# Bias of the dense rows added by VectorE instead of a TensorE product, in a graph network of four blocks

## The diff under test

The bias of the dense rows of layers 1 and 2 is no longer a product into the bank. VectorE adds a float32 bias row to the bank and writes all 264 columns to a new tile `q` in SBUF (`shifted`), which frees the bank; the exponential (ScalarE) and the activation (VectorE) read `q`; the copy of the 8 scores is gone, and the score store reads `q` in pieces of 8 floats. `q` holds two groups, and so the addition waits for the score store of two groups before. The stages are set in a new order: in `layer2`, VectorE does weight, addition of half 0, activation of half 1 (of the group before), walk, addition of half 1, total, activation of half 0. A few tiles of `gat` share memory to make room.

```diff
K["onesb"] = sb("onesb", [P, P], BF16)
         for m, w in (("b1", 2 * D), ("cb", GROUP), ("g1", WIDE[0]), ("g2", WIDE[1]), ("g3", WIDE[2])):
             K["bias_" + m] = sb("bias_" + m, [P, w], BF16)
+        for n in range(2):
+            K[f"row_g{n + 1}"] = sb(f"row_g{n + 1}", [P, WIDE[n]])
         K["isq_out"] = sb("isq_out", [P, GROUPS * PER])
         K["whh"] = sb("whh", [D, 3 * D])
         K["wih"] = sb("wih", [D, 3 * D])
...
         lng, lnb, lnbb = sb("lng", [D, 1]), sb("lnb", [D, 1]), sb("lnbb", [D, P])
         b2 = sb("b2", [P, D])
         rows = {"b1": K["b1"]}
-        for m, w in (("cb", D), ("g1", WIDE[0]), ("g2", WIDE[1]), ("g3", WIDE[2])):
+        for m, w in (("cb", D), ("g3", WIDE[2])):
             rows[m] = sb("row_" + m, [P, w])
+        rows["g1"], rows["g2"] = K["row_g1"], K["row_g2"]
         rest = [sb(f"rest{c}", [P, WIDE[0]]) for c in range(2)]
         parts = [sb(f"part{c}", [P, WIDE[0]], BF16) for c in range(3)]
         pt = ctx.enter_context(nc.psum_tensor("ho_pt", [P, 512], F32))
...
 
     def __init__(self, nc, K, n, sb, ps, sem, pP):
         self.K, self.n, self.kb, self.w = K, n, KBS[n], 2 * HEADS[n]
-        self.weight, self.bias = (K["g1d"], K["g2d"])[n], K[f"bias_g{n + 1}"]
+        self.weight, self.bias = (K["g1d"], K["g2d"])[n], K[f"row_g{n + 1}"]
         self.x = sb("hx", [D, RG, self.kb * GROUP])
         self.e, self.h = sb("he", [P, PER, HC]), sb("hh", [P, RG, PER, HC])
-        self.hT, self.sd = sb("hhT", [D, RG, 2, GROUP]), sb("hsd", [P, RG, PER * self.w])
+        self.hT, self.q = sb("hhT", [D, RG, 2, GROUP]), sb("hq", [P, 2, PER, WIDE[n]])
         self.pP, self.pT = pP, ps("hpT", [D, 2, 2 * P])
         self.s_ld = [sem(f"hld{b}") for b in range(RG)]
         self.s_hst, self.s_hTst, self.s_sdst = ([sem(f"{m}{b}") for b in range(RG)] for m in ("hhst", "hhTst", "hsdst"))
-        self.s_mm, self.s_e, self.s_h, self.s_turn, self.s_hT = (sem("h" + m) for m in ("mm", "e", "h", "turn", "hT"))
+        self.s_mm, self.s_q, self.s_e, self.s_h, self.s_turn, self.s_hT = (sem("h" + m) for m in ("mm", "q", "e", "h", "turn", "hT"))
         self.hg, self.sdg = grouped(K["rows"][n + 1]), grouped(K["sd"][n])
 
     def tile(self, half, j, banks):
...
     def store_h(self, sp, i, b):
         sp.wait_ge(self.s_h, tile_upto(i, b, PER - 1))
         sp.dma_start(self.hg[RG * i + b], flat(self.h[:, b])).then_inc(self.s_hst[b], 16)
-        sp.dma_start(self.sdg[RG * i + b], self.sd[:, b]).then_inc(self.s_sdst[b], 16)
+        sp.dma_start(self.sdg[RG * i + b].rearrange("p (j w) -> p j w", j=PER), self.q[:, b % 2, :, HC:]).then_inc(self.s_sdst[b], 16)
 
     def store_hT(self, sp, i, b):
         sp.wait_ge(self.s_hT, half_upto(i, b, 1))
...
         pe.wait_ge(self.s_ld[b], 16 * i + 16)
         for j in range(2):
             t, bank = self.tile(half, j, banks)
-            pe.wait_ge(self.s_h, tile_upto(i, b, t) - len(banks))
-            pe.matmul(bank[:, 0:WIDE[self.n]], self.K["onesb"][:, :], self.bias[:, :], start=True, stop=False)
+            pe.wait_ge(self.s_q, tile_upto(i, b, t) - len(banks))
             for kb in range(self.kb):
                 rhs = self.weight[:, :] if self.n == 0 else self.weight[:, kb, :]
                 at = kb * GROUP + t * P
-                last = pe.matmul(bank[:, 0:WIDE[self.n]], self.x[:, b, at:at + P], rhs, start=False, stop=(kb == self.kb - 1))
+                last = pe.matmul(bank[:, 0:WIDE[self.n]], self.x[:, b, at:at + P], rhs, start=(kb == 0), stop=(kb == self.kb - 1))
             last.then_inc(self.s_mm, 1)
 
-    def exp(self, act, i, b, half, banks):
+    def shifted(self, v, i, b, half, banks):
+        v.wait_ge(self.s_sdst[(b + 2) % RG], 16 * i + (32 if b >= 2 else 16))
+        v.wait_ge(self.s_h, tile_upto(i, b, 2 * half + 1) - 2 * PER)
         for j in range(2):
             t, bank = self.tile(half, j, banks)
-            act.wait_ge(self.s_mm, tile_upto(i, b, t))
+            v.wait_ge(self.s_mm, tile_upto(i, b, t))
+            v.tensor_tensor(self.q[:, b % 2, t, :], bank[:, 0:WIDE[self.n]], self.bias[:, :], ALU.add).then_inc(self.s_q, 1)
+
+    def exp(self, act, i, b, half):
+        for t in (2 * half, 2 * half + 1):
+            act.wait_ge(self.s_q, tile_upto(i, b, t))
             act.wait_ge(self.s_h, tile_upto(i, b, t) - PER)
-            act.activation(self.e[:, t, :], bank[:, 0:HC], ACT.Exp, bias=self.K["neg1"][:, 0:1]).then_inc(self.s_e, 1)
-
-    def elu(self, v, i, b, half, banks):
+            act.activation(self.e[:, t, :], self.q[:, b % 2, t, 0:HC], ACT.Exp, bias=self.K["neg1"][:, 0:1]).then_inc(self.s_e, 1)
+
+    def elu(self, v, i, b, half):
         v.wait_ge(self.s_hst[b], 16 * i + 16)
-        v.wait_ge(self.s_sdst[b], 16 * i + 16)
         v.wait_ge(self.s_turn, half_upto(i, b, half, RG))
-        for j in range(2):
-            t, bank = self.tile(half, j, banks)
+        for t in (2 * half, 2 * half + 1):
             v.wait_ge(self.s_e, tile_upto(i, b, t))
-            v.tensor_copy(self.sd[:, b, t * self.w:(t + 1) * self.w], bank[:, HC:WIDE[self.n]])
-            v.scalar_tensor_tensor(self.h[:, b, t], self.e[:, t, :], 1.0, bank[:, 0:HC], ALU.min, ALU.max).then_inc(self.s_h, 1)
+            v.scalar_tensor_tensor(self.h[:, b, t], self.e[:, t, :], 1.0, self.q[:, b % 2, t, 0:HC], ALU.min, ALU.max).then_inc(self.s_h, 1)
 
     def turn(self, pe, i, b, half):
         pe.wait_ge(self.s_h, tile_upto(i, b, 2 * half + 1))
...
 
     def transfers(self, sp, first, count, at):
         return [(lambda i, b: self.load(sp, i, b), at, 2, first, count, 0),
-                (lambda i, b: self.store_h(sp, i, b), at + 4, 2, first, count, 0),
+                (lambda i, b: self.store_h(sp, i, b), at + 3, 2, first, count, 0),
                 (lambda i, b: self.store_hT(sp, i, b), at + 5, 2, first, count, 0)]
 
     def tensor(self, pe, first, count, at, banks):
         return [[(lambda i, b, half=half: self.product(pe, i, b, half, banks), at + half, 2, first, count, 0) for half in range(2)],
-                [(lambda i, b, half=half: self.turn(pe, i, b, half), at + 1 + half, 2, first, count, 0) for half in range(2)]]
+                [(lambda i, b, half=half: self.turn(pe, i, b, half), at + 2 + half, 2, first, count, 0) for half in range(2)]]
 
     def scalar(self, act, first, count, at, banks):
-        return [[(lambda i, b, half=half: self.exp(act, i, b, half, banks), at + half, 2, first, count, 0) for half in range(2)],
-                [(lambda i, b, half=half: self.take(act, i, b, half), at + 1 + half, 2, first, count, 0) for half in range(2)]]
+        return [[(lambda i, b, half=half: self.exp(act, i, b, half), at + half, 2, first, count, 0) for half in range(2)],
+                [(lambda i, b, half=half: self.take(act, i, b, half), at + 2 + half, 2, first, count, 0) for half in range(2)]]
 
     def vector(self, v, step, first, count, at, banks):
-        return [(lambda i, b, half=half: self.elu(v, i, b, half, banks), at + half, 2, first, count, 0) for half in range(2)]
+        return [[(lambda i, b, half=half: self.shifted(v, i, b, half, banks), at + half, 2, first, count, 0) for half in range(2)],
+                [(lambda i, b, half=half: self.elu(v, i, b, half), at + 1 + half, 2, first, count, 0) for half in range(2)]]
 
     def prime_pe(self, pe):
         pe.sem_inc(self.s_mm, PER * RG)
...
         act.sem_inc(self.s_hT, 2 * RG)
 
     def prime_v(self, v):
-        v.sem_inc(self.s_h, PER * RG)
+        for s in (self.s_q, self.s_h):
+            v.sem_inc(s, PER * RG)
 
 
 class Next:
...
                 N.free(sp)
                 for s in (*s_accst, *s_x3st):
                     sp.sem_inc(s, 16)
-                turns(sp, U, RG, [(load, 0), (store_acc, 1), (store_x3, 5), (lambda i, k: N.store(sp, i, k), 7),
-                                  (lambda i, b: A.load(sp, i, b), AL - 3), (lambda i, b: A.store_h(sp, i, b), AL + 1),
+                turns(sp, U, RG, [(load, 0), (lambda i, b: A.store_h(sp, i, b), AL), (store_acc, 1), (store_x3, 5),
+                                  (lambda i, k: N.store(sp, i, k), 7), (lambda i, b: A.load(sp, i, b), AL - 3),
                                   (lambda i, b: A.store_hT(sp, i, b), AL + 1)],
                       tail=[(U + 1, lambda: load(XI, XK)), (U + 9, lambda: store_x3(XI, XK)), (U + 11, lambda: N.store(sp, XI, XK))])
                 A.landed(sp)
...
                 step(v.memset(acc[:, RG - 1, 1, :], 0.0))
                 prime(v, s_w, s_walk, s_y, s_mv)
                 A.prime_v(v)
-                turns(v, U, RG, [(weight, 0), (lambda i, b: A.elu(v, i, b, 0, (0, 1)), AL - 1), (walk, 1), (total, 3),
-                                 (lambda i, b: A.elu(v, i, b, 1, (0, 1)), AL - 1)], step, 3,
+                turns(v, U, RG, [(weight, 0), (lambda i, b: A.shifted(v, i, b, 0, (0, 1)), AL - 1), (lambda i, b: A.elu(v, i, b, 1), AL), (walk, 1),
```

(27 more changed lines are left out.)

## What the kernel has to compute

```python
def _gat(x, src, dst, W, a_src, a_dst, b, concat):
    h = (x @ W).reshape(n, h_, c_)
    e = (h * a_src).sum(-1)[src] + (h * a_dst).sum(-1)[dst]
    e = jnp.where(e > 0, e, 0.2 * e)
    m = jax.ops.segment_max(e, dst, num_segments=n)
    w = jnp.exp(e - m[dst])
    denom = jax.ops.segment_sum(w, dst, num_segments=n)
    alpha = w / (denom[dst] + 1e-16)
    out = jax.ops.segment_sum(h[src] * alpha[:, :, None], dst, num_segments=n)
    ...
    return out + b
loops = jnp.arange(n, dtype=edge_index.dtype)        # every node also has an edge to itself
...
h = jax.nn.elu(_gat(x, src, dst, W1, as1, ad1, b1, True) + x @ s1W + s1b)
h = jax.nn.elu(_gat(h, src, dst, W2, as2, ad2, b2, True) + h @ s2W + s2b)
h = jax.nn.elu(_gat(h, src, dst, W3, as3, ad3, b3, False) + h @ s3W + s3b)
```

## Baseline

| | |
|---|---|
| time, median of 3 | 7187.42 us (7184.12 to 7189.78) |
| the profiled execution | 7175.28 us |
| its span | 7173.5 us, 114659 instructions |
| mean granted TensorE clock | 0.836 |
| PE, TensorE matmul | 4519.5 us (63%) |
| DVE, VectorE | 3955.9 us (55%) |
| ACT, ScalarE | 3245.7 us (45%) |
| POOL, GpSimd | 4401.0 us (61%) |
| dense rows of layer 1, first to last activation | 2731.6 to 3683.0 us |
| dense rows of layer 2, first to last activation | 3726.9 to 4583.8 us |

### Profiler output for the unedited kernel

One profiled execution on the slowest core, in us unless ns is written; L12 is line 12 of the kernel. 1 busy time (PEld: TensorE's weight loads), 2 busy tenths in 40 slices (PEclk: granted clock), 3 DMA queues, 4 the chain that ended last, 5 costly groups with the idle time before them and its releaser, 6 DMA issues. The chain is left out here.

```text
span 7173.5 us, 114659 instructions
## 1 busy us (share of the span) xinstructions
PE 4519.5 (63%) x20838; PEld 3280.2 (46%) x20838; DVE 3955.9 (55%) x13464; ACT 3245.7 (45%) x8658; POOL 4401.0 (61%) x5237
## 2 busy tenths in 40 slices
PE   1222249993366666777779799866688702666664
PEld 0111124552255555666658588655577601333332
DVE  4444446666588884444443666544777604555554
ACT  0111124447678885555545355433355401444443
POOL 2777777754666653333347466577677675666665
PEclk9999999995577777888889899955899955888887
DMA  5222236437766665666669699854799801333332
GB/s 188 44 44 44 44 67 127 129 128 249 221 191 209 207 208 178 216 217 218 216 215 321 238 355 355 281 161 149 226 298 302 264 11 34 94 91 93 90 93 69
DMA packets 789952, 1235.16 MB, mean 172 GB/s; under 512 B 254262, under 2 KB 398078, under 8 KB 788152
## 3 DMA queue, kind: packets, MB, share of 16 engines
q1 hardware_dynamic: 641608, 1015.13, 42.7%
q0 software_dynamic: 148208, 218.65, 13.4%
HBM read 580.93 MB, written 656.29 MB: 172 GB/s over the span
## 5 line engine op out<-in xcount | busy, mean ns | idle before, releaser
L486 POOL DMA_INDIRECT g_got<-rows,srcb x588 | 608.8, 1035 | 409.6 <-DVE g_diff L2164 238.6
L486 POOL DMA_INDIRECT g_seen<-sd,srcb x588 | 577.4, 982 | 243.7 <-issue 182.1
L486 POOL DMA_INDIRECT g_got<-rows,hidx x588 | 572.8, 974 | 179.2 <-issue 179.2
L2326 PE MATMUL g_pY<-g3w,g_dT 128*128 128x512 f32 (+1 forms) x1568 | 630.9, 562 | 0.0
L486 POOL DMA_INDIRECT l_got<-x,edge_idx x393 | 373.1, 949 | 242.5 <-DVE l_bu L1387 139.4
L2383 ACT ACTIVATE g_heads<-g_pY,g_s 128x128 f32<-128x128 f32 x1176 | 325.4, 375 | 389.5 <-PE g_pY L2326 389.5
L640 PE MATMUL e_psT<-ident,e_acc 128*128 128x128 f32 x196 | 92.8, 474 | 627.3 <-DVE e_acc L595 627.3
L2310 PE MATMUL g_pT<-ident,g_diff 128*128 128x128 f32 x980 | 202.1, 332 | 448.6 <-DVE g_diff L2164 447.6
L2164 DVE TENSOR_TENSOR g_diff<-g_got 128x512 f32<-128x512 f32 (+1 forms) x294 | 176.4, 600 | 551.3 <-DMA g_got<-rows,hidx 548.9
L2326 PEld LDWEIGHTS g_pY<-g3w,g_dT 128*128 128x128 f32 x1568 | 342.7, 225 | 266.5 <-issue 247.2
L486 POOL DMA_INDIRECT e_xs<-in_x,e_slot x392 | 381.4, 973 | 119.5 <-issue 115.5
(11 more groups left out here) (509 smaller groups left out, 15474.4 us busy)
## 6 DMA issues: line engine op xcount, KB each, us to landing
g_pre<-home_pre SPq DMA_DIRECT2D x198, 264.0 KB
rows<-g_h SPq DMA_DIRECT2D x198, 256.0 KB
rows<-l_hh SPq DMA_DIRECT2D x98, 512.0 KB, 3.6
turned<-l_hhT SPq DMA_DIRECT2D x98, 512.0 KB, 4.3
g_hx<-turned SPq DMA_DIRECT2D x98, 512.0 KB
rows<-g_hh SPq DMA_DIRECT2D x98, 512.0 KB
turned<-g_hhT SPq DMA_DIRECT2D x98, 512.0 KB, 4.6
accd<-g_acc SPq DMA_DIRECT2D x196, 256.0 KB
```

Source lines behind the costliest of these rows:

```text
L486: return pool.indirect_dma_start(dst, None, table, bass.IndirectOffsetOnAxis(idx, 0))
L2326: last = pe.matmul(to, dT[:, k % 2, kb, t * P:(t + 1) * P], rhs, start=(kb == 0), stop=(kb == KB - 1))
```

## Timing with the edit

Run time went up by 9.7%.

The changed kernel takes 7878.19 us (median of 4, 7872.65 to 7894.75) beside 7187.14 us for the kernel before in the same rounds: 1.0965 of it, 95% interval 1.0948 to 1.0983. It is 691 us slower.

What follows compares the result with a forecast made beforehand. It took TensorE and VectorE together to bound the first layer's dense rows, as a loop of in-order waits, and TensorE alone the second's. Sum: 7187 + 127 + 40 - 15, about 7340 us, range 7225 to 7460.

Steps and rivals of the forecast that it cites:

- +167 us on the first layer's dense rows: Dense rows of layer 1: +127 us for late transposes of half 0 and +40 us for TensorE's lower clock.
- The step that failed: Second layer's dense rows: TensorE alone bounds, -43 us for the bias products, of which only a third, -15 us, was expected.
- The reason given there, the score store: Second layer: the addition waits for the small store of two groups ago, now in four times as many pieces, transfers busy.
- the saving of 43 us: Second layer's dense rows: one bias product less per tile, 0.44 us per group over 98 groups, -43 us.
- the path: First layer: half 0's transposes wait for addition (0.41), totals (2.30) and two activations (0.82 us), starting 1.5 us later.
- +127 us on that: First layer: transposes 1.5 us later, half 0 saves 0.22, leaving 1.3 us in each of 98 rounds.
- +40 on a lower clock: First layer: a second gap in TensorE's work leaves it longer at the 1.2 GHz level, +40 us.
- the forecast's own rival for this layer: TensorE stays at 2.4 GHz, first layer's loop under 10 us, both layers save 0.11 us per tile: about 7140 us; faster 0.13.

## Looking back

### Why the prediction was wrong

The forecast was slower, at 7340 us, with 7225 to 7460 as its range. The kernel is slower, but at 7878 us: +691 us instead of +153. That it is slower was forecast for another reason: the forecast put +167 us on the first layer's dense rows and -15 on the second's, and they measured +34 and +652.

**The main cause was not in the forecast.** In the second layer's dense rows, SyncE issues stores and loads from one list in order. The change put the store of group g's rows one place earlier, ahead of the load of group g + 2. It also put VectorE's activation of g's second half behind the addition for group g + 1, which waits for the products of g + 1. So SyncE stood at the store for 8.4 us per group (387.9 us in 46 groups; before, 61.1 us in 48), each load went out only when TensorE had already worked through the first half of the group ahead of it, and TensorE waited 507 us in all for its input. A group took 10.7 us by itself where it had taken 5.0. With the store's place alone put back (one digit) the kernel took 7304.5 us: 574 of the 691 us. With the store left and the activation put ahead of the addition it took 7424.55 us. The kernel before with only the store moved early took 7270.06 us, +80. Most of the loss needs both halves of the loop.

**The step that failed** was the one that priced the second layer at -15 us. It argued from a full TensorE and busy transfers (457 of 460 us, share 1.01) and looked for what might keep the saving from showing. It never followed SyncE's list: which wait stands ahead of the load, and what that wait now stands behind. A stretch that is bound by an engine before stays bound by it only as long as its inputs are issued early. Measured: +295 us by itself and +357 beside the edges, where the forecast had -15 for both. Part of it is clock: with the waits TensorE's granted clock in the second layer by itself fell from 1.00 to 0.81, and its work per group rose from about 4.9 to 6.3 us though a product per tile was gone. The forecast looked for a lower clock in the first layer only.

**The reason given there, the score store, did not show.** The forecast held that the addition's wait for the score store, four times as many pieces, would eat most of the saving of 43 us. With the scores packed into one piece per partition, and the wait moved to four groups before, the kernel took 7856.51 us in a single execution where the changed one took 7878.19; with the store's place put back as well, 7296.75 against 7304.5, no difference beyond the intervals. Both packed kernels give VectorE one more addition of 0.17 us per tile. A wait of 2.2 us per group for that store did show once the main loop was broken, but it ran beside the loads' wait and cost nothing of its own. The Trainium skill, DMA: Bandwidth & Descriptors, "Why small descriptors are slow (HBM only)", gives each piece a fixed cost. No run here measured that cost by itself. In the traces the store in four times the pieces kept SyncE for 0.56 us instead of 0.33, and the time did not show it.

**The first layer: the path was right, the size was not.** A round there has two halves of dense rows beside VectorE's walk (the running sum) and its total. The forecast said that the transposes of half 0 would wait for addition, total and activation, 3.5 us after half 1's products (0.41 + 2.30 + 0.82). They did: 3204.49 to 3207.95. It then put +127 us on that and +40 on a lower clock. Measured: +34 us, 985.1 against 951.4. The clock went the other way. Where the round had one gap of 2.3 us, the granted clock was 0.85 over the stretch; with two gaps of 2.0 and 1.7 us it was 0.94. TensorE's work from the walk to the end of half 1's products took 2.54 us (3201.95 to 3204.49) where it had taken 4.4, with two bias products and at a granted 0.61. TensorE's busy time per round fell from 7.5 to 6.4 us (691.32 / 900 x 9.71, 599.11 / 940 x 10.05), and the rounds came out at 10.05 us instead of 9.71. This came close to the forecast's own rival for this layer, full clock in spite of the late transposes and a round under 10 us. The second gap is also not where the forecast had it: TensorE stopped ahead of another product, which writes a bank that the total reads and so waits until the total has signalled its sums (154 us in 92 rounds), and most of the transposes' delay lay in the shadow of that wait.

**In the first layer the order was the cost, not the addition.** With the store's place put back and the total ahead of the addition again in the first layer, the kernel took 7126.22 us, 0.9912 of before. Layer 1 took 815.9 us with the additions in it, 135 below before. How much of that comes from the bias, and how much from the other moves in the lists (half 1's activation ahead of the walk, the store first in SyncE's round), was not tried.

**What stays open:** with the store's place put back, the second layer is still 65 us above before (288.3 and 587.7 against 260.3 and 551.0), though its products are shorter, and that the whole, 7304.5 us, falls into the forecast's range is luck: both of its layer sums are off there too (+39 us in the first layer, +65 in the second). TensorE still waits for its input, 32 us of 200. In the timeline a load goes out at 3903.34 and its product starts at 3908.38, 5.0 us later; before, a load went out at 3854.86 for the products that began at 3860.87, 6.0 us. The load now stands behind the store of transposes that were put one place later. That this is the cause was argued, not tried; nor was it parted from the one more step by VectorE between product and activation, or from the change's other move beside the edges, where SyncE now takes the dense rows' transfers ahead of the edge loop's load.

### What to carry to other kernels

When a change moves a store or the work that it waits for, read the queue's list as a chain: for each load, which wait stands ahead of it, what releases that, and whether this needs the product that the previous load feeds. An engine that is 99% busy says that its inputs come early now, not that they will. Where loads and stores share one list, put the load ahead of the store that may block. The Trainium skill, Perfetto Trace Analysis, "DMA Optimizations", suggests one issuing engine for inputs and another for outputs; no run here tried that.

### What the runs showed of the hardware

In the first layer's dense rows the granted clock went with the order of the stages. From 2760 to 3540 us it was 0.84 and 0.85 in the two kernels with the old order, 0.93 to 0.95 in the five with the order of the changed kernel, which has two waits of TensorE in each round instead of one, and 0.90 with the total moved ahead.

The busy share does not tell the clock. In the first layer TensorE was busy for 691 us of 900 at a granted 0.85 before, for 599 of 940 at 0.94 after, and for 601 of 790 at 0.91 with the total moved ahead. In the second it was the other way round: 236 of 240 at 1.00 before, 300 of 510 at 0.81 after. A lower clock also makes the same work last longer, so that these shares are in part its effect.

```profile
3202.60:3207.00 4.40, 4.40 (x19) 3.47 (x20) 1.88 (x9) 1.73 (x4) 1.78 (x5) 0.61 0.58 149
3207.00:3210.40 3.40, 3.38 (x25) 2.65 (x23) 1.08 (x5) 2.98 (x9) 1.59 (x2) 1.00 1.02 386
```

These two lines are one round of the first layer before the change, behind a wait of 2.2 us. The Trainium skill, TensorE: Matmul & The Clock Gate, "What's actually happening", has the clock at either 1.2 or 2.4 GHz. The stretches' means between them fit a mix of both: here 4.4 us at 0.61, followed by 3.4 us at 1.00. What decided the level in these rounds wasn't tried.

The mean clock of a whole execution tells little of its time: the kernel before took 7188.21 us at 0.837 and 7190.08 us at 0.776.
